# Late query, key and value products from rounded parts and rests, and new programs for all engines

## The diff under test

`w_qkv1` is split by GpSimd into a rounded copy, kept in the space of `qs`, and a rest `w_qkv1_lo`; the split waits for the last score tile. Each of the 6 query, key and value products of 256 columns (one for the queries and two for keys and values, per half) becomes three products of rounded operands. Besides this, every table of step numbers is new, on all engines: among others, three extra products on unused data (`FILL`) become two, the ScalarE roundings of the first experts' weights (`W1_HI`) go from steps 136 to 160 to steps 101 to 128, and in GpSimd's order the four subtractions `w1_0` to `w1_3` go ahead of `scale1`, `pieces5`, `pieces6` and `rstd1_0`, while `parts0` goes ahead of `residual0` and `pieces7`.

```diff
-POST_AT = [{"onT": 146, "on_sb": 145, "proj": 149, "r1": 146, "z": 148, "turn2": 160, "x1": 168, "logits": 174,
-           "group": 177, "gexp": 178, "expert": 178, "eexp": 182, "comb": 180, "cturn": 191, "cT": 190, "bias": 195,
+POST_AT = [{"onT": 149, "on_sb": 148, "proj": 158, "r1": 157, "z": 163, "turn2": 172, "x1": 174, "logits": 179,
+           "group": 172, "gexp": 184, "expert": 174, "eexp": 191, "comb": 176, "cturn": 199, "cT": 198, "bias": 202,
...
-END = 333
-FILL = [336, 228, 336, 42, 336, 336, 336, 336, 336, 336, 336, 336, 336, 336, 336, 336, 336, 336, 336, 336, 336, 336,
-        219, 336]
+END = 332
+FILL = [335, 335, 335, 335, 21, 335, 335, 335, 335, 335, 335, 335, 335, 335, 335, 335, 335, 227, 335, 335, 335, 335,
+        335, 335]
...
-W1_HI = [136, 137, 156, 160]
-POOL_AT = {"heads0": 1, "heads1": 4, "heads2": 6, "shifted0": 7, "heads3": 12, "shifted1": 13, "shifted2": 16,
-           "heads4": 15, "heads5": 18, "shifted3": 23, "heads6": 25, "shifted4": 28, "heads7": 30, "shifted5": 32,
-           "shifted6": 38, "shifted7": 45, "rest_k1": 2, "rest_q1": 3, "pieces0": 5, "conv0": 8, "conv1": 10,
-           "pieces1": 9, "conv2": 11, "conv3": 17, "pieces2": 14, "conv4": 19, "conv5": 21, "xnb": 22, "pieces3": 20,
-           "fills": 0, "scale0": 26, "pieces4": 24, "scale1": 31, "w1_0": 34, "pieces5": 29, "w1_1": 35, "w1_2": 40,
-           "pieces6": 36, "scale2": 33, "w1_3": 41, "rstd1_0": 37, "residual0": 39, "pieces7": 43, "rstd1_1": 52,
-           "residual1": 53, "rstd2_0": 54, "rstd3_0": 55, "rstd2_1": 56, "rstd3_1": 57, "power": 58, "shared_parts":
-           27, "parts0": 42, "parts1": 44, "parts2": 46, "parts3": 47, "parts4": 48, "parts5": 49, "parts6": 50,
-           "parts7": 51}
+W1_HI = [101, 102, 126, 128]
+POOL_AT = {"heads0": 1, "heads1": 4, "heads2": 7, "shifted0": 8, "heads3": 12, "shifted1": 13, "shifted2": 19,
+           "heads4": 14, "heads5": 20, "shifted3": 24, "heads6": 27, "shifted4": 28, "heads7": 31, "shifted5": 35,
+           "shifted6": 39, "shifted7": 44, "rest_k1": 2, "rest_q1": 3, "pieces0": 5, "conv0": 6, "conv1": 9,
+           "pieces1": 11, "conv2": 10, "conv3": 16, "pieces2": 15, "conv4": 17, "conv5": 18, "xnb": 22, "pieces3": 21,
+           "fills": 0, "scale0": 25, "pieces4": 26, "scale1": 33, "w1_0": 29, "pieces5": 32, "w1_1": 30, "w1_2": 34,
+           "pieces6": 38, "scale2": 37, "w1_3": 36, "rstd1_0": 40, "residual0": 43, "pieces7": 42, "rstd1_1": 52,
+           "residual1": 54, "rstd2_0": 55, "rstd3_0": 56, "rstd2_1": 57, "rstd3_1": 58, "power": 59, "qkv1_parts": 53,
+           "shared_parts": 23, "parts0": 41, "parts1": 45, "parts2": 46, "parts3": 47, "parts4": 48, "parts5": 49,
+           "parts6": 50, "parts7": 51}
...
+        def qkv1_hi(lo, hi):
+
+            return qs[:, 0, lo:hi]
...
                 if s == LIN_AT[h]["q"]:
                     pe.wait_ge(gb.read, gb.start(f"lq_{h}"))
                     pe.wait_ge(gc.read, gc.full(f"turn4_{h}"))
-                    pe.matmul(ps_b[:, 0:SH], w_qkv1[:, 0:P], xT1[:, h, :], start=True, stop=True).then_inc(gb.made, 1)
+                    pe.wait_ge(qkv1_split, 2)
+                    pe.matmul(ps_b[:, 0:SH], qkv1_hi(0, P), xT1_hi[:, h, :], start=True, stop=False)
+                    pe.matmul(ps_b[:, 0:SH], qkv1_hi(0, P), xT1_lo[:, h, :], start=False, stop=False)
+                    pe.matmul(ps_b[:, 0:SH], w_qkv1_lo[:, 0:P], xT1_hi[:, h, :], start=False, stop=True).then_inc(gb.made, 1)
                 if s == LIN_AT[h]["kv"]:
                     pe.wait_ge(gb.read, gb.start(f"lkv_{h}"))
                     pe.wait_ge(gc.read, gc.full(f"turn4_{h}"))
+                    pe.wait_ge(qkv1_split, 2)
                     for t in range(TH):
-                        mm = pe.matmul(ps_b[:, 2 * P * t:2 * P * (t + 1)], xT1[:, h, t * P:(t + 1) * P], w_qkv1[:, P:3 * P],
-                                       start=True, stop=True)
+                        o, at = ps_b[:, 2 * P * t:2 * P * (t + 1)], slice(t * P, (t + 1) * P)
+                        pe.matmul(o, xT1_hi[:, h, at], qkv1_hi(P, 3 * P), start=True, stop=False)
+                        pe.matmul(o, xT1_hi[:, h, at], w_qkv1_lo[:, P:3 * P], start=False, stop=False)
+                        mm = pe.matmul(o, xT1_lo[:, h, at], qkv1_hi(P, 3 * P), start=False, stop=True)
                     mm.then_inc(gb.made, 1)
...
+            def qkv1_parts():
+
+                pool.wait_ge(t_made, ITEMS * NI)
+                pool.wait_ge(w_lin1, 16 * 4)
+                p.tensor_copy(qkv1_hi(0, 3 * P), w_qkv1[:]).then_inc(qkv1_split, 1)
+                pool.wait_ge(qkv1_split, 1)
+                p.tensor_tensor(w_qkv1_lo[:], w_qkv1[:], qkv1_hi(0, 3 * P).bitcast(F32), ALU.subtract).then_inc(qkv1_split, 1)
```

More of the change, by code:

```diff
@@ L48 @@
 UNITS = 17
[L49 to L56, removed]
[3 rows of a table removed]
-      "p": 153, "p_end": 156, "scan": 149, "res": 164, "res_sum": 163, "s_turn": 222, "s_tok": 212, "u0": 8, "u1": 13,
-      "v": 1, "u0_sb": 6, "u1_sb": 10, "v_sb": 1, "k1_whole": 3, "q1_whole": 5, "q0": 0, "q0_hi": 0, "q0_sum": 0}
@@ L62 @@
-POST_AT = [{"onT": 146, "on_sb": 145, "proj": 149, "r1": 146, "z": 148, "turn2": 160, "x1": 168, "logits": 174,
-           "group": 177, "gexp": 178, "expert": 178, "eexp": 182, "comb": 180, "cturn": 191, "cT": 190, "bias": 195,
-           "bias_add": 182, "x1_lo": 174}, {"onT": 213, "on_sb": 207, "proj": 215, "r1": 188, "z": 191, "turn2": 220,
-           "x1": 210, "logits": 223, "group": 194, "gexp": 213, "expert": 195, "eexp": 214, "comb": 197, "cturn": 229,
-           "cT": 217, "bias": 231, "bias_add": 200, "x1_lo": 193}]
@@ L67 @@
[L67 to L71, removed]
[3 rows of a table removed]
-GATE1_AT = [{"lsum": 216, "score": 218, "top8": 219, "rep": 224, "mask": 225, "tsum": 227, "comb": 229, "cturn1": 256,
-            "cT1": 233, "bias1": 259, "bias1_sb": 248}, {"lsum": 273, "score": 275, "top8": 277, "rep": 279, "mask":
-            281, "tsum": 282, "comb": 284, "cturn1": 301, "cT1": 311, "bias1": 305, "bias1_sb": 291}]
@@ L78 @@
[L78 to L89, removed]
@@ new lines @@
+SHIFT = [19, 39, 62, 81, 102, 131, 153, 176]
+SHIFTED = [19, 41, 62, 79, 99, 129, 152, 170]
+WEIGHTED = [[34, 41, 46, 50], [58, 66, 67, 74], [87, 88, 97, 101], [115, 116, 121, 132], [140, 144, 163, 164], [169,
+            170, 174, 175], [182, 186, 187, 188], [198, 203, 204, 205]]
+OUTPUT = [50, 83, 107, 129, 162, 175, 186, 202]
+TURN = [85, 94, 112, 135, 167, 180, 191, 207]
+WRITTEN = [85, 97, 115, 135, 169, 173, 175, 179]
+AT = {"k1": 3, "k1_hi": 3, "k1_sum": 335, "q1": 4, "q1_hi": 5, "q1_sum": 335, "k2": 12, "k2_hi": 10, "k2_sum": 15,
[3 rows of a table added]
+      "z1_gate": 96, "p": 107, "p_end": 126, "scan": 125, "res": 133, "res_sum": 137, "s_turn": 220, "s_tok": 210,
+      "u0": 1, "u1": 7, "v": 10, "u0_sb": 1, "u1_sb": 7, "v_sb": 11, "k1_whole": 4, "q1_whole": 8, "q0": 0, "q0_hi":
+      0, "q0_sum": 0}
@@ new lines @@
+POST_AT = [{"onT": 149, "on_sb": 148, "proj": 158, "r1": 157, "z": 163, "turn2": 172, "x1": 174, "logits": 179,
+           "group": 172, "gexp": 184, "expert": 174, "eexp": 191, "comb": 176, "cturn": 199, "cT": 198, "bias": 202,
+           "bias_add": 177, "x1_lo": 171}, {"onT": 209, "on_sb": 204, "proj": 211, "r1": 181, "z": 184, "turn2": 219,
+           "x1": 209, "logits": 222, "group": 188, "gexp": 212, "expert": 189, "eexp": 214, "comb": 191, "cturn": 228,
+           "cT": 216, "bias": 230, "bias_add": 194, "x1_lo": 187}]
@@ new lines @@
+UP = [[190, 194, 195, 210, 212, 215, 217, 221], [223, 225, 229, 231, 234, 237, 238, 242]]
+HIDDEN = [[190, 194, 203, 205, 206, 207, 208, 211], [213, 215, 217, 219, 220, 221, 222, 224]]
+DOWN = [[206, 208, 213, 214, 216, 218, 224, 226], [232, 233, 235, 236, 239, 240, 243, 245]]
+SUM = [[178, 180, 182, 183, 185, 186, 190, 192], [197, 199, 202, 203, 205, 206, 208, 211]]
+TAIL_AT = [{"stats2": 193, "z2": 195, "gain": 196, "tanh": 218, "w": 198, "ws": 200, "stats3": 201, "xn1": 204,
[3 rows of a table added]
+GATE1_AT = [{"lsum": 210, "score": 212, "top8": 214, "rep": 215, "mask": 218, "tsum": 219, "comb": 222, "cturn1": 255,
+            "cT1": 231, "bias1": 258, "bias1_sb": 229}, {"lsum": 269, "score": 270, "top8": 271, "rep": 272, "mask":
+            275, "tsum": 277, "comb": 279, "cturn1": 303, "cT1": 300, "bias1": 307, "bias1_sb": 287}]
@@ new lines @@
+LIN_AT = [{"q": 249, "q_sb": 251, "kv": 246, "kv_sb": 226}, {"q": 294, "q_sb": 289, "kv": 280, "kv_sb": 247}]
+LIN2_AT = [{"vk": 284, "vk_sb": 260, "num": 288, "on": 264, "oT": 293, "oT_sb": 251, "pr": 312, "s1": 293}, {"vk":
+           335, "vk_sb": 335, "num": 315, "on": 303, "oT": 325, "oT_sb": 309, "pr": 328, "s1": 311}]
+FFN1 = {"up": [247, 248, 250, 253, 256, 259, 261, 262, 264, 266, 268, 270, 271, 272, 273, 277, 278, 285, 289, 292,
+        296, 298, 299, 301, 302, 305, 310, 313, 316, 318, 319, 321, 323, 326], "gelu": [227, 228, 229, 230, 232, 233,
```

(40 more changed lines are left out.)

## What the kernel has to compute

```python
    x = L0_attn_x
    xn = _layernorm(x, axis=-1)
    s = _L0_attn_ref(xn, ...)          # short convolution, gate, scan over the tokens
    g = _silu(_L0_ffn_ref(xn, ...))    # 16-head attention, then a mixture of 8 experts
    x = x + s * g
    xn = _layernorm(x, axis=-1)
    s = _L1_attn_ref(xn, L1_attn_W_qkv, L1_attn_W_proj, L1_attn_b_proj)
    g = _silu(_L1_ffn_ref(xn, ...))    # mixture of 15 experts and a shared one
    x = x + s * g
...
    def _L1_attn_ref(x, W_qkv, W_proj, b_proj):
...
        qkv = jnp.einsum('bnc,oc->bno', x, W_qkv)
        qkv = qkv.reshape(Bx, Nx, 3, Cx).transpose(0, 2, 3, 1)
        q, k, v = (qkv[:, 0], qkv[:, 1], qkv[:, 2])
        q = jax.nn.relu(q.reshape(Bx, h, D, Nx))
        k = jax.nn.relu(k.reshape(Bx, h, D, Nx)).transpose(0, 1, 3, 2)
...
        vk = jnp.einsum('bhdn,bhne->bhde', v, k)
        out = jnp.einsum('bhde,bhen->bhdn', vk, q)
```

## Baseline

| what | value |
| --- | --- |
| time, median of 3 | 175.13 us (174.62 to 175.22) |
| profiled execution | 174.82 us, span of its slowest core 172.9 us (cores 171.6 to 172.9) |
| TensorE busy | 163.0 us, 94%, 1158 matmuls |
| VectorE busy | 135.1 us, 78% |
| ScalarE busy | 98.4 us, 57% |
| GpSimd busy | 91.5 us, 53% |
| mean granted TensorE clock, this core | 0.999 |

### One profiled run, no edit

The page is one execution under the profiler, slowest core; times in us unless marked ns, Lnnn a source line. Parts: engine busy times, 40 slices in busy tenths (PEclk is TensorE's granted clock), DMA queues, the critical chain, the costliest instruction groups (busy, mean ns, idle before and its releaser), DMA issues.

```text
span 172.9 us, 3594 instructions; the slowest of 8 cores (171.6 to 172.9 us)
## 1 busy us (share of the span) xinstructions
PE 163.0 (94%) x1158; PEld 124.6 (72%) x1158; DVE 135.1 (78%) x394; ACT 98.4 (57%) x206; POOL 91.5 (53%) x115
## 2 busy tenths in 40 slices
PE   7998989999999999799799999999999999999990
PEld 6763435545555666456697989999999998999980
DVE  1575999978698575998742557977999998989994
ACT  2298748677755688784785454467554533523430
POOL 7577699999998966958939732020200129000000
PEclk9999999999999999999999999999999999999999
DMA  5789998100000000000000000000000000000011
GB/s 113 182 167 338 307 351 316 59 0 0 4 0 0 0 4 0 0 0 4 0 2 4 0 2 0 4 0 0 4 0 2 0 4 0 0 4 4 0 34 30
DMA packets 4320, 8.37 MB, mean 48 GB/s; under 512 B 823, under 2 KB 3406, under 8 KB 3918
## 3 DMA queue, kind: packets, MB, share of 16 engines
q1 hardware_dynamic: 3742, 7.89, 15.3%
q10 hardware_dynamic: 560, 0.25, 0.6%
HBM read 7.88 MB, written 0.26 MB: 47 GB/s over the span
## 4 chain that ended last, share of the span: by engine, by line
PE 69%; DVE 16%; DMA 5%; SPq 4%; issue 3%; ACT 1%; POOL 1%; DVEq 0%; ACTq 0%; POOLq 0%
PE bank L799 9%; PE bank L674 8%; PE bank L563 7%; PE bank L544 7%; PE bank L575 7%; DVE nm L1117 6%; DMA w_out<-in_w_out 5%; PE bank L782 5%; PE bank L784 5%; PE bank L783 5%; PE bank L503 2%; PE bank L657 2%; PE bank L658 2%; PE bank L659 2%; DVE acc L1375 1%
## 5 line engine op out<-in xcount | busy, mean ns | idle before, releaser
L1117 DVE TENSOR_REDUCE nm<-bank 128x1 f32<-128x512 f32 x64 | 41.5, 685 | 7.1 <-PE bank L544 6.9
L910 ACT ACTIVATE probs<-bank 128x512 f32<-128x512 f32 x44 | 24.6, 597 | 10.2 <-PE bank L563 9.1
L544 PE MATMUL bank<-ks,qm 128*128 128x512 f32 x64 | 27.2, 462 | 1.9 <-DVE nm L1117 1.4
L563 PE MATMUL bank<-qx,ks 128*128 128x512 f32 x64 | 28.2, 470 | 0.6 <-POOL qx L1524 0.6
L1007 ACT ACTIVATE gel<-bank,vec 128x256 f32<-128x256 f32 x34 | 16.0, 474 | 22.2 <-PE bank L784 20.2
L544 PEld LDWEIGHTS bank<-ks,qm 128*128 128x128 f32 x64 | 11.9, 188 | 14.0 <-DVE nm L1117 10.0
L799 PE MATMUL bank<-fc,a 128*128 128x128 f32 x120 | 18.7, 280 | 0.0
L965 ACT ACTIVATE hz<-bank,vec 128x256 f32<-128x256 f32 x32 | 13.4, 470 | 8.8 <-PE bank L674 6.6
L1375 DVE SCALAR_TENSOR_TENSOR acc<-bank,comb_all,acc 128x128 f32<-128x128 f32 x60 | 18.1, 342 | 0.2
L563 PEld LDWEIGHTS bank<-qx,ks 128*128 128x128 f32 x64 | 11.6, 188 | 8.8 <-issue 3.4
L1462 POOL TENSOR_SCALAR rstd<-mv 128x2 f32<-128x2 f32 x6 | 1.4, 227 | 31.2 <-DVE mv L1093 31.2
(11 more groups left out here) (241 smaller groups left out, 379.2 us busy)
## 6 DMA issues: line engine op xcount, KB each, us to landing
w<-in_w SPq DMA_DIRECT2D x2, 1024.0 KB, 12.2
fc<-in_fc SPq DMA_DIRECT2D x1, 1920.0 KB, 14.0
fc<-in_fc SPq DMA_DIRECT2D x1, 960.0 KB, 16.9
rows<-in_rows SPq DMA_DIRECT2D x1, 512.0 KB
w_dt<-in_w_dt SPq DMA_DIRECT2D x1, 256.0 KB, 6.5
sfc<-in_sfc SPq DMA_DIRECT2D x1, 256.0 KB, 8.3
out<-x_all SPq DMA_DIRECT2D x2, 128.0 KB, 1.9
w_in<-in_w_in SPq DMA_DIRECT2D x1, 192.0 KB, 5.4
```

The costliest lines, as they stand in the source:

```text
L544: pe.matmul(ps_m[i % 2][:], q, k, start=True, stop=True).then_inc(s_made, 1)
L563: pe.matmul(ps_t[j % 2][:], ks[:, g, kt * P:(kt + 1) * P], qx[:, n % 2, 2 * rp:2 * rp + 2, :], start=True, stop=True).then_inc(t_made, 1)
L910: a.activation(prob(j), ps_t[j % 2][:], ACT.Exp, scale=SCALE).then_inc(exp_done, 1)
L1117: v.tensor_reduce(nm[:, n % 2, t, r:r + 1], ps_m[i % 2][:], AX, ALU.max, negate=True).then_inc(s_read, 1)
```

## A guess before measuring

The prediction took TensorE, busy for 163.0 of 172.9 us, to bound the kernel. Savings of 0.5 us (products), 0.4 us (extra product) and 0.5 us (new order) were summed to about 1.4 us, 175.13 to 173.8 us, range 172.2 to 175.6 us.

## Timing with the edit

The edit saved 0.52% of the run time.

The changed kernel takes 174.09 us (median of 5, 173.88 to 174.63) against 175.13 us: a ratio of 0.9948, 95% interval 0.9925 to 0.9972, or 1.0 us less. It is faster, by an amount right at half a per cent. The profiled execution took 174.63 us, its slowest core 172.8 us.

What follows compares the result with a forecast made beforehand.

Steps and rivals of the forecast that it cites:

- TensorE bounds the late stage, so what its products lose shortens the end: Late query, key and value products on TensorE: six products at 0.08 us saved each give 0.5 us.
- one extra product less: TensorE: one product on unused data, of the same float32 shape, goes and saves 0.4 us.
- GpSimd's long operations slow VectorE's small ones, and the new order gives 0.5 us back around the first half's gate: First half's norm and gate chain, 70 to 90 us: at most 1.9 us of TensorE's idle time returns, 0.5 us taken.
- the split of the weights falls where GpSimd has room: GpSimd after the last scores: splitting the late weights takes about 1.5 us, where it has room.
- The way to the other side: New attention waits or split-delayed second-half norms: two 1 us waits give 176.0 us; slower by over 0.5% had chance 0.16.

## Afterwards

### Why the forecast came out right although most of its sum was wrong

The forecast was 173.8 us, faster by about 1.3 us; measured were 174.09 us, faster by 1.0 us (0.9948, 0.9925 to 0.9972). The range held it. The sum behind it did not hold term by term. (Its terms, 0.5, 0.4 and 0.5 us, add up to 1.4 us, which gives 173.7 us and not 173.8.)

**The main cause.** The gain is the new order's, not the products'. It came ahead of the last product of the first layer's experts: from the first transpose of the input that stretch is 1.5 us shorter, 111.3 instead of 112.7 us. Between 55 and 85 us of it, around the first half's norm and gate chain, TensorE's idle time fell from 1.89 to 0.43 us on all eight cores. Two waits are gone there: 0.94 us for VectorE's norm, whose two operations took 2.06 us together while GpSimd's masked copies ran and take 0.60 us now, and 0.58 us for a later masked copy. What a held norm costs was tried the other way round: with only the four subtractions of the experts' weights, and the roundings that feed them, moved late in the new order, so that two of them fall on the norm, the norm took 2.54 us, the stretch grew by 2.0 us, and the kernel was slower than before the change (1.0096). That run lays other operations on the norm than the kernel before had there, so it shows the price of such a meeting and not that this one made the whole 1.5 us. Behind the last expert product the new order lost 0.7 us: the late stage, from there to the last down product of the second layer's units, is 49.50 us instead of 48.79; giving only the second layer its old order brought 0.5 us of that back. 1.5 less 0.7 is 0.8 us, which the traces show at the end, and the times show 1.0. The same kernel once more, on another chip, was 0.9 us faster by the median span of a core, but not by the time of its slowest core (0.9996, 0.9959 to 1.0033).

**Step: TensorE bounds the late stage, so what its products lose shortens the end, 0.5 us.** Wrong; this is the step that failed. The products are cheaper on TensorE as was read, 3 times 0.12 us instead of 0.43. With float32 products put back in the new order the late stage was 49.51 us instead of 49.50, and with the new products alone in the old order 48.77 instead of 48.79. The reading took TensorE's full line (10.00 of 10 us busy) for a bound. But that line holds waiting too: with the float32 products back, TensorE had 0.5 us more work in a stage of the same length and was idle for 0.46 us of it instead of 0.44. And VectorE in the same stretches was busy for 9.2 to 9.8 of 10 us. With VectorE's additions cut to a quarter of their columns the stage fell to 47.86 us, and only then did the dearer products show, with 0.22 of their 0.5 us. Nor does VectorE bound the stage alone: 5.6 us less work for it brought 1.6 us.

**Step: one extra product less, 0.4 us.** Not seen, as far as the runs can tell: none puts the third one back. Without the two that are left, 0.86 us of TensorE's work, both stretches stayed where they were (111.1 and 49.51 us) and the median span of a core went from 171.5 to 171.3 us. Where the second had stood, TensorE was idle for the 0.43 us instead, waiting for the experts' weights of the second half.

**Step: GpSimd's long operations slow VectorE's small ones, and the new order gives 0.5 us back around the first half's gate.** Right in its mechanism, wrong in place and size. The gate chain itself did not become shorter (7.2 us before, 7.8 after, its 128x8 operations still up to 1.1 us long against 0.17 alone). The norm in front of it did, by 1.5 us, as no long GpSimd operation runs beside it now. The forecast had the right suspect and the right bound, 1.9 us of idle time, but took 0.5 us of it where 1.46 us came back.

**Step: the split of the weights falls where GpSimd has room.** Wrong in the old order, true in the new. With the products alone in the old order the split fell on the second half's norm operations, which took 1.59 us instead of 0.60, and the kernel became slower, 1.0065 (1.0038 to 1.0092). In the new order the first of them is held as well (the two take 1.1 us), but leaving the split out gained nothing: the stretch was 111.2 us without it and 111.0 to 111.3 us with it.

**The way to the other side** was named as new waits in the attention stretch, or the split holding the second half's norm. Such waits did come: in the first 20 us behind the first transpose TensorE's idle time rose from 0.92 to 1.90 us (on every core with a new wait of 0.55 us or more for VectorE's key tiles), and 0.7 us less of it elsewhere ahead of the last expert product made up for most of that. In the second layer, which the forecast had taken as untouched, the new order cost 0.7 us. The two terms that never arrived (0.9 us) and the order's net gain of 1.0 us instead of 0.5 nearly made up for each other; that the time was met is luck.

**What holds a VectorE operation.** VectorE's norm operation of 128x128 took 0.34 us alone and 0.51 to 1.31 us beside a GpSimd operation, and it ended with it, within 0.1 us; the row maxima, which are reductions and read PSUM, took 0.68 us beside the same operations, their usual time. The Trainium skill, "SBUF — State Buffer", section "Who interferes with whom", says that VectorE and GpSimd share a port pair that one holds for a whole instruction while the other waits, that a `tensor_scalar` can use both of VectorE's ports, and that an operation with two SBUF inputs contends too while reductions don't. The trace agrees: the norm is a `tensor_scalar`, one subtraction is 1.28 us and the norm operation held by it 1.31 us; an operation of 128x8 with two SBUF inputs took 1.13 us beside a subtraction instead of 0.17; and the gate chain's reductions took 0.16 us with or without one beside them.

**What stays open.** How the 1.5 us divide between the shorter norm, the masked copy that TensorE no longer waits for and the changed order of maxima, scores and weighted sums. No run moves the masked copies off the norm in the old order, and the one that laid them onto it in the new order did so by putting back all of GpSimd's old order, which cost 25 us through the convolution's late sums and told nothing on this; the run with the four subtractions also delayed GpSimd's later work by 1.9 us. In the late stage TensorE is idle for 0.43 us more than before, 0.31 us of it in one wait for VectorE near the end; the last 0.2 us of the longer stage, which its old order did not bring back, were not traced.

### What to carry to other kernels

Before the saving of an engine is added to a sum, look at whether another engine is as full in the same stretch; where both are above nine tenths, a saving on one alone may bring nothing, as here the 0.5 us of products did. And look at what the engine waits for next: an extra product taken away in front of such a wait left 0.43 us of idle time in its place. A better measure than busy time is the distance between two fixed instructions on the same engine, which in the late stage here repeated to 0.05 us on all cores and so told a 0.2 us effect. When work is added to GpSimd, look for which VectorE operation it will run beside: a norm of 0.34 us can become 1.3 us, and what hangs on it is what counts.

### What the runs showed of the hardware that was not expected

- A VectorE norm operation doesn't just slow down beside a long GpSimd one, it is held to its end: two norm operations that take 0.60 us took 2.54 us beside two subtractions of 2.52 us, 2.06 us beside two masked copies of 2.04 us, and 1.59 us beside a cast and a subtraction of 1.57 us in all (102.51 to 104.08 us).
- Two matmuls on unused data, 0.86 us, cost at most 0.2 us in a kernel whose TensorE is 94% busy.
